# Second norm and router logits inside the scan loop, an inverse permutation by one-hot products, and expert tiles that gather their rows and scatter to the output

**Profile.** The page is one execution under the profiler, slowest core; times in us unless marked ns, Lnnn a source line. Parts: engine busy times, 40 slices in busy tenths (PEclk is TensorE's granted clock), DMA queues, the critical chain, the costliest instruction groups (busy, mean ns, idle before and its releaser), DMA issues.

```text
span 3543.3 us, 44609 instructions
## 1 busy us (share of the span) xinstructions
PE 2942.6 (83%) x10606; PEld 1833.4 (52%) x10607; DVE 2772.5 (78%) x2416; ACT 2112.8 (60%) x5070; POOL 2783.8 (79%) x1663
## 2 busy tenths in 40 slices
PE   3888888888888888888888888888888646199995
PEld 2555555555555555555555555555554345066663
DVE  0899999999999999999999999999999951022224
ACT  2777777777777777777777777777776511022221
POOL 0999999999999999999999999999999801611111
PEclk6999999999999999999999999999999955599997
DMA  6433333333333333333333333333333160221103
GB/s 163 164 127 118 118 118 117 124 129 127 118 118 119 118 118 123 121 118 121 127 129 120 121 127 130 119 117 118 117 111 112 52 186 13 74 58 53 45 27 126
DMA packets 102268, 395.23 MB, mean 112 GB/s; under 512 B 10549, under 2 KB 71775, under 8 KB 85135
## 3 DMA queue, kind: packets, MB, share of 16 engines
q1 hardware_dynamic: 96351, 383.10, 32.3%
q0 software_dynamic: 5744, 10.56, 0.9%
HBM read 352.50 MB, written 41.12 MB: 111 GB/s over the span
## 4 chain that ended last, share of the span: by engine, by line
PE 32%; DVE 25%; issue 20%; POOL 16%; ACT 3%; DMA 1%; SPq 1%; DVEq 1%; POOLq 0%; ACTq 0%
DVE da_ps L1088 18%; POOL dbu_s L580 9%; PE up_ps L1013 7%; PE misc L871 6%; DVE dbu_s L1088 5%; PE y_ps L918 5%; POOL hp L591 4%; PE dn_ps L1033 3%; PE y_ps L913 2%; POOL sorted_x L630 2%; PE misc L894 2%; POOL delta L553 2%; ACT da_ps L763 2%; PE up_ps L978 1%; PE y_ps L930 1%
## 5 line engine op out<-in xcount | busy, mean ns | idle before, releaser
L580 POOL TENSOR_TENSOR dbu_s<-b_all,du 128x822 f32<-128x822 f32 x1024 | 1805.7, 1792 | 3.8 <-DMA b_all<-bc_rows 3.8
L763 ACT ACTIVATE da_ps<-delta,a_neg 128x274 f32<-128x274 f32 x3072 | 1344.0, 480 | 564.6 <-DVE hc L1099 498.5
L1088 DVE TENSOR_TENSOR_SCAN da_ps<-da_ps,dbu_s 128x825 f32<-128x825 f32 x704 | 1314.5, 1867 | 160.2 <-ACT da_ps L763 160.2
L918 PE MATMUL y_ps<-hc,ident 128*128 128x512 f32 (+1 forms) x2816 | 1118.9, 522 | 299.5 <-DVE hc L1099 298.0
L918 PEld LDWEIGHTS y_ps<-hc,ident 128*128 128x128 f32 x2816 | 499.2, 189 | 821.8 <-DVE hc L1099 426.4
L1099 DVE TENSOR_TENSOR hc<-da_ps,c_all 128x822 f32<-128x822 f32 x704 | 713.8, 1014 | 73.8 <-DVE da_ps L1088 0.5
L591 POOL TENSOR_TENSOR hp<-dbu_s,c_all 128x822 f32<-128x822 f32 x320 | 571.5, 1786 | 75.3 <-DVE dbu_s L1088 67.9
L1088 DVE TENSOR_TENSOR_SCAN dbu_s<-da_ps,dbu_s 128x825 f32<-128x825 f32 x320 | 597.0, 1866 | 2.8 <-ACT da_ps L763 2.8
L913 PE MATMUL y_ps<-hp,ident 128*128 128x512 f32 (+1 forms) x1280 | 493.9, 508 | 0.0
L637 POOL DMA_INDIRECT token_y<-ys,tok_u x76 | 72.6, 955 | 349.1 <-DVE ys L1235 339.6
L913 PEld LDWEIGHTS y_ps<-hp,ident 128*128 128x128 f32 x1280 | 242.4, 189 | 199.5 <-issue 153.5
(11 more groups left out here) (136 smaller groups left out, 2653.5 us busy)
## 6 DMA issues: line engine op xcount, KB each, us to landing
b_all<-bc_rows SPq DMA_DIRECT2D x64, 2192.0 KB, 8.4
c_all<-bc_rows SPq DMA_DIRECT2D x64, 2192.0 KB, 8.4
xt<-in_patches SPq DMA_DIRECT2D x32, 591.0 KB, 3.7
w_s<-in_w SPq DMA_DIRECT2D x3, 3072.0 KB, 35.1
sorted_x<-zero_s SPq DMA_DIRECT2D x1, 7334.0 KB, 36.2
xs<-sorted_x SPq DMA_DIRECT2D x76, 96.5 KB, 1.9
h<-h_s SPq DMA_DIRECT2D x32, 222.8 KB
hres<-h SPq DMA_DIRECT2D x32, 222.8 KB
```

The source lines that it names most:

```text
L580: gp.tensor_tensor(dbu_s[:, u % SLOTS, :, 1:LP], b_all[k][:, n:n + 1, :].to_broadcast([128, J, L]), du[:, k, :, :], ALU.mult).then_inc(dbu ...
L763: e = act.activation(da_ps[:, u % 2, LP * j + 1:LP * j + LP], delta[:, k, j, :], ACT.Exp, scale=a_neg[:, J * k + j, n:n + 1])
L918: mm = pe.matmul(y_ps[:, a:b], ident[:, :], hc[:, (dve_units(0, u) + 2 * ND * p) % RING, a:b], start=False, stop=last)
L1088: dve.tensor_tensor_scan(o, a, b, 0.0, ALU.mult, ALU.add).then_inc(scan_ok, 1)
```

**Old kernel.**

| | us |
|---|---|
| median of three runs | 3548.02 (3547.88 to 3548.78) |
| the profiled execution, its time | 3545.04 |
| its span | 3543.3 |
| busy: TensorE, VectorE, ScalarE, GpSimd | 2942.6, 2772.5, 2112.8, 2783.8 |
| busy in 86.6 us of the loop (1000 to 1086.6): TensorE, VectorE, ScalarE, GpSimd | 76.23, 80.91, 62.36, 83.04 |
| first exponentials of the loop | 99.1 |
| last scan of the loop starts | 2834.9 |
| busy TensorE in 3300 to 3400 (expert tiles) | 100.00 |
| granted clock of TensorE: in the loop (250 to 3100), 2935 to 2970, 3300 to 3400 | 0.96, 0.50, 1.00 |

**Task.**

```python
h = tok(x, conv_w, conv_b, cls_token, pos_emb)            # 16x16 patches -> 192
h = concatenate([h, txt], axis=1)                          # (32, 274, 192)
h = h + mamba(layernorm(h))     # in_proj, conv of 3, SiLU, scan in both directions, gate, out_proj
x2 = layernorm(h)
route = softmax(x2 @ router_w + router_b)                  # (.., 8)
max_prob, max_ind = max(route), argmax(route)
out = zeros_like(x2)
for e in range(8):
    xe = where(max_ind == e, x2, 0)
    oe = (silu(xe @ w1[e]) * (xe @ w2[e])) @ w3[e]         # 192 -> 512 -> 192
    out = out + where(max_ind == e, oe, 0)
h = h + out.astype(bfloat16) * max_prob
```

**Change tried.**

- Norm and logits: `h0` is reloaded into the right half of a two-part row `xh` (normed row, residual row). After the output projection ScalarE norms the rows within the next batch's units (`LN2_AT`), TensorE transposes them ("s") and multiplies by the router's weights ("l"), and the rows go to DRAM as rows of 384 numbers. The logits lie as 96 columns of up to 99 tokens instead of 69 of 128.
- Routing ends in an inverse permutation: for each of the 96 columns GpSimd makes a one-hot matrix of the row in the tile, VectorE two of the tile, scaled by token number and by probability, and a product sums them in PSUM to the token and probability of each slot.
- An expert tile gathers its rows by an indirect transfer, VectorE adds the scaled result to the residual, and an indirect transfer scatters it to the output. `sorted_x`, `token_y` and the last pass are gone. The tiles are unrolled.
- Expert weights load during the last batch's scans, into the space of b_all, c_all and dbu_s.
- Set-up: no zero fill of `sorted_x`, ScalarE starts with the embedding before the weights are in, and the constants are made at the start.

```diff
-                (8, "e", 0, 0), (9, "e", 1, 0), (11, "dt", 0, 0), (12, "bc", 0, 0),
+                (7, "s", 0, 0), (8, "e", 0, 0), (9, "e", 1, 0), (10, "s", 1, 0), (11, "dt", 0, 0), (12, "bc", 0, 0),
...
+        LN2_AT = {9: (0, 2), 10: (2, 3), 21: (3, 4), 27: (4, 6), 28: (6, 9), 29: (9, 10), 30: (10, 11), 31: (11, 12)}
+        LN2_OPS = 12
...
-            sp.wait_ge(zero_ok, 2)
-            sp.dma_start(sorted_x.rearrange("(t p) d -> p t d", p=128),
-                         zero_s[:, :].unsqueeze(1).to_broadcast([128, NX, D + 1])).then_inc(zero_out, 16)
...
+            def store_xh(b, p):
+                sp.wait_ge(ln2, LN2_OPS * b + LN2_OPS)
                 for t in range(3):
+                    sp.dma_start(xh_d[bass.ds(L * b + OFF[t], ROWS[t]), :], xh[p][0:ROWS[t], t, :]).then_inc(xh_out[p], 16)
...
+            for k, (dst, src) in enumerate(((w1_s, w1), (w2_s, w2))):
+                sp.wait_ge(dbu_ok, UN * (B - 1) + NS * k + NS)
+                sp.wait_ge(hc_full, dve_units(B - 1, NS * k + NS))
+                sp.wait_ge(hp_full, pool_units(B - 1, NS * k + NS))
+                sp.dma_start(dst, src).then_inc(w3_in, 16)
+                if k == 0:
+                    store_xh(B - 2, 0)
+            sp.wait_ge(scan_ok, UN * B)
+            sp.dma_start(w3_s, w3).then_inc(w3_in, 16)
+            store_xh(B - 1, 1)
...
-            for t in range(NT):
-                gp.indirect_dma_start(sorted_x, bass.IndirectOffsetOnAxis(ap=slot_u[:, t:t + 1], axis=0),
-                                      xn2[:, t, :], None).then_inc(scat, 16)
...
+            for c in range(NT):
+                if c >= RQ:
+                    gp.wait_ge(inv_ok, c - RQ + 1)
+                gp.tensor_scalar(pick_row[c % RQ][:, :], cols[:, :], row_f[:, c:c + 1], None, ALU.is_equal)\
+                  .then_inc(row_ok, 1)
+
+            def gather(t):
+                if t >= NXS:
+                    gp.wait_ge(o_ok, t - NXS + 1)
+                gp.indirect_dma_start(xs[t % NXS][:, :], None, xh_d,
+                                      bass.IndirectOffsetOnAxis(ap=idx_u[:, t:t + 1], axis=0)).then_inc(xs_in[t % NXS], 16)
+
+            def scatter(t):
+                gp.wait_ge(o_ok, t + 1)
+                if t > 0:
+                    gp.wait_ge(o_out[(t - 1) % NOS], 16 * ((t - 1) // NOS) + 16)
+                gp.indirect_dma_start(out, bass.IndirectOffsetOnAxis(ap=idx_u[:, t:t + 1], axis=0),
+                                      o_s[t % NOS][:, :], None).then_inc(o_out[t % NOS], 16)
...
-            act.wait_ge(w2_in, 16 * W2_DMAS)
             act.preload_act_table_set("natural_log_exp_and_others")
-            act.activation(a_neg[:, :, :], alog[:, :, :], ACT.Exp).then_inc(set2, 1)
-            act.wait_ge(set2, SET2)
+            act.wait_ge(clear1, 6)
...
+            def norm2(b, p, a, z, o_last):
...
+                    elif op < 4:
+                        t = op - 1
+                        act.wait_ge(ln2, c + 1)
+                        act.activation(junk[0:ROWS[t], t, :], xh[p][0:ROWS[t], t, D:2 * D], ACT.Square,
+                                       bias=mean[0:ROWS[t], t:t + 1], accum_out=lst2[0:ROWS[t], 2, t:t + 1]).then_inc(ln2, 1)
...
+                elif kind == "l":
+                    pe.wait_ge(misc_free, s_ready)
+                    for t in range(3):
+                        for h in range(2):
+                            mm = pe.matmul(m[0:ROWS[t], E * t:E * t + E], x2T[:, h, OFF[t]:OFF[t] + ROWS[t]], rw_s[:, h, :],
+                                           start=(h == 0), stop=(h == 1), skip_group_check=True)
...
+            for c in range(NT):
+                pe.wait_ge(row_ok, c + 1)
+                pe.wait_ge(tile_ok, c + 1)
+                pe.matmul(inv_ps[:, 0:2 * NX], pick_row[c % RQ][:, :],
+                          pick_tile[c % RQ][:, :, :].rearrange("p a t -> p (a t)"),
+                          start=(c == 0), stop=(c == NT - 1)).then_inc(inv_ok, 1)
...
+                    dve.scalar_tensor_tensor(o_s[v % NOS][:, :], ys[v % 2][:, :], prob_s[:, v:v + 1],
+                                             xs[v % NXS][:, D:2 * D], ALU.mult, ALU.add).then_inc(o_ok, 1)
```

More of the change, by code:

```diff
@@ L52, in early_fusion_kernel @@
         ident = sb(top, "ident", [128, 128])
-        zero_s = sb(top, "zero_s", [128, D + 1])
+        zero_s = sb(top, "zero_s", [128, D])
+        lg = sb(top, "lg", [128, NT, E])
+        tri = sb(top, "tri", [128, 128])
+        ones = sb(top, "ones", [128, 128])
+        cols = sb(top, "cols", [128, 128])
+        tok1 = sb(top, "tok1", [128, NT])
+        dummy1 = sb(top, "dummy1", [128, 1])
+        outside = sb(top, "outside", [128, 3])
+        prio = sb(top, "prio", [128, E])
+        start_f = sb(top, "start_f", [1, NX])
+        rb_s = sb(top, "rb_s", [128, E])
+        xh = [sb(top, f"xh{p}", [R0, 3, 2 * D]) for p in range(2)]
         s2c = ExitStack()
@@ L113, in early_fusion_kernel @@
         yg = sb(s2, "yg", [128, J, L])
+        rows_bc = [sb(s2, f"rows_bc{k}", [128, 2, NS, L]) for k in range(2)]
+        b_all = [rows_bc[k][:, 0, :, :] for k in range(2)]
+        c_all = [rows_bc[k][:, 1, :, :] for k in range(2)]
+        dbu_s = sb(s2, "dbu_s", [128, SLOTS, J, LP])
         ps2 = ExitStack()
@@ L123, in early_fusion_kernel @@
         s3 = ExitStack()
[L124 to L136, removed]
+        w1_s, w2_s = [rows_bc[k][0:DH, :, :, :].rearrange("p a n l -> p (a n l)")[:, 0:2 * E * HID]
+                      .rearrange("p (a e h) -> p a e h", a=2, e=E) for k in range(2)]
+        w3_s = dbu_s[:, :, :, :].rearrange("p s j t -> p (s j t)")[:, 0:HC * E * D].rearrange("p (c e d) -> p c e d", c=HC, e=E)
         lt = sb(s3, "lt", [128, NT, E])
@@ L141, in early_fusion_kernel @@
         onehot = sb(s3, "onehot", [128, NT, E])
[L142 to L145, removed]
+        place = sb(s3, "place", [128, NT, E])
+        cnt = sb(s3, "cnt", [128, E, NT + 1])
+        keep = sb(s3, "keep", [128, E, NT + 1])
         cum = sb(s3, "cum", [128, E, NT + 1])
@@ L149, in early_fusion_kernel @@
         ends = sb(s3, "ends", [128, E + 1])
-        prio = sb(s3, "prio", [128, E])
         slot_f = sb(s3, "slot_f", [128, NT])
-        slot_u = sb(s3, "slot_u", [128, NT], u32)
-        start_f = sb(s3, "start_f", [1, NX])
+        slot_i = sb(s3, "slot_i", [128, 3, NT], i32)
+        row_f = sb(s3, "row_f", [128, NT])
+        tile_f = sb(s3, "tile_f", [128, NT])
         texp = sb(s3, "texp", [1, NX])
         texp_i = sb(s3, "texp_i", [1, NX], i32)
[L156 to L159, removed]
+        RQ = 8
+        pick_row = [sb(s3, f"pick_row{n}", [128, 128]) for n in range(RQ)]
+        pick_tile = [sb(s3, f"pick_tile{n}", [128, 2, NX]) for n in range(RQ)]
+        empty = sb(s3, "empty", [128, NX])
+        idx_f = sb(s3, "idx_f", [128, NX])
+        idx_u = sb(s3, "idx_u", [128, NX], u32)
+        prob_s = sb(s3, "prob_s", [128, NX])
+        NXS = 6
+        NOS = 3
+        xs = [sb(s3, f"xs{n}", [128, 2 * D]) for n in range(NXS)]
         xsT = [sb(s3, f"xsT{p}", [DH, 2, 128]) for p in range(2)]
@@ L164, in early_fusion_kernel @@
         ys = [sb(s3, f"ys{p}", [128, D], bf16) for p in range(2)]
-        yr = sb(s3, "yr", [128, NT, D], bf16)
+        o_s = [sb(s3, f"o_s{n}", [128, D]) for n in range(NOS)]
         s3.close()
@@ L172, in early_fusion_kernel @@
         ps3.close()
[L173 to L177, removed]
+        rank_ps, cnt_ps, inv_ps = up_ps[:, 0, :, :], up_ps[:, 1, :, :], dn_ps
+        assert NH * E <= 512 and 2 * NX <= 512
         w1_in = sem("w1_in")
@@ L214, in early_fusion_kernel @@
         gated = sem("gated")
[L215 to L223, removed]
-        wr_in = sem("wr_in")
[L225 to L230, removed]
+        xh_out = [sem(f"xh_out{p}") for p in range(2)]
+        consts = sem("consts")
+        pad_out = sem("pad_out")
+        ln2 = sem("ln2")
+        wr_in = sem("wr_in")
         route = sem("route")
+        mark_ok = sem("mark_ok")
         rexp = sem("rexp")
         rank_ok = sem("rank_ok")
-        scat = sem("scat")
-        xs_in = [sem(f"xs_in{p}") for p in range(2)]
+        row_ok = sem("row_ok")
+        tile_ok = sem("tile_ok")
+        inv_ok = sem("inv_ok")
+        idx_ok = sem("idx_ok")
+        xs_in = [sem(f"xs_in{n}") for n in range(NXS)]
         xsT_ps = sem("xsT_ps")
@@ L341, in is_unit @@
             return not isinstance(i, int) or 0 <= i < B
[L343 to L348, removed]
         def all_batches(eng, body):
             body(0, 0, 0)
-            with eng.Fori(0, (B - 4) // 2) as g:
+            body(1, 1, 0)
+            with eng.Fori(1, (B - 4) // 2) as g:
+                body(2 * g, 0, g)
                 body(2 * g + 1, 1, g)
-                body(2 * g + 2, 0, g + 1)
-            for i in range(B - 3, B):
+            for i in range(B - 4, B):
                 body(i, i % 2, i // 2)
[L359 to L378, removed]
         @block.sync
@@ L473, in _ @@
```

(155 more changed lines are left out.)

390 lines of the change are left out of this document (153 added, 237 removed), and 2 rows, old and new, of the table USES.

**Predicted.** It took GpSimd and VectorE to share the scan loop's limit and TensorE to bound the expert tiles; 3548 + 15 - 25 - 139 - 39 = 3360 us, range 3320 to 3410 us.

**Effect.** Run time went down by 5.6%.

The changed kernel takes 3350.05 us (median of 4 runs, 3349.62 to 3351.50) against 3547.95 for the kernel before; the ratio is 0.9444 with a 95% interval of 0.9431 to 0.9457, so it is 5.6% faster. The forecast was 3360 us.

A forecast was written before the change was run, and what follows sets the result against it.

The forecast's parts named there:

- The loop: Scan loop: added norm and copies mostly absorbed by ScalarE and TensorE, costing 0.5 us a batch, 15 us in all.
- Set-up: Before the loop: zero fill (28.9 us) and store of h0 (8.8 us) leave SyncE's queue; 25 of 38 us booked as saved.
- The last scan to the experts: Last store of h1 to first expert product: 241 us replaced by 102, a saving of 139 us.
- a later mark: The last store of h1 (2847.4 us), from which the forecast counted 241 us to the first expert product.
- The one-hot products: Routing after the loop: 96 TensorE products of 152 columns at 0.61 us, 58 us, the new tail's longest piece.
- The expert tiles: Expert stage: stays bound by TensorE at 5.4 us a tile, GpSimd's two indirect transfers needing about 2 us.
- The end: After the last expert product: 45.6 us shrink to 6 for a product, its combination and one scatter, saving 39 us.
- the way to 3558 us: Expert tiles: gather and scatter waits set 8 us pace instead of 5.4, adding 198 us; chance of slower 0.03.
- The four terms: Whole kernel: loop +15 us, set-up -25, last store of h1 to first expert product -139, end -39.

**Why the prediction was right, and where a step of it missed.**

The forecast was 3360 us and the kernel took 3350.05, 197.9 us less than before. The main cause is the place of the second norm and the router's logits. Run as a stage of their own they had kept all else waiting: from the last scan's start to the taking up of the logits it was 139.0 us, with the store and reload of the rows, 69 tiles of statistics on VectorE and 69 of transposes and products on TensorE at a granted clock of 0.50, the lower level of 1.2 GHz. Inside the scan loop they run on ScalarE and TensorE, which the loop leaves free for some 24 and 10 us of 86. Only the last batches' share is left behind the loop, and the stretch is 21.2 us, 117.8 less, for 11.0 us more in the loop. The rest is the set-up (29.4 us), the one-hot products and one gather in place of 69 scatters (27.4 us, from 92.2 to 64.8) and the missing last pass (31.4 us). A run tested the place: the same operations put behind the loop, one batch after another, in an otherwise unchanged copy of the changed kernel, took 3583.7 us, 233.6 more than with them inside. That is more than the place gained here, as this form needs 248 us up to the logits and the old one 139.

Point by point:

- **The loop, +15 us forecast, +11.0 measured.** The forecast took 0.5 us a batch for the added work. The batches outside the hardware loop bear that out: they take 86.14 us, against 85.64 with norm and logits left out and 85.55 before the change. What the forecast did not have is VectorE's stop where the hardware loop jumps back. It was about 2.1 us, 13 times, in the kernel before, where it made a pair of batches 0.5 us longer; with norm and logits in the loop it is gone. With them left out it is about 3.2 us, 12 times, and makes a pair 1.5 us longer, so that this loop was 4.9 us longer without norm and logits than with them. Why the stop differs no run isolates.
- **Set-up, -25 us forecast, -29.4 measured.** The forecast counted the zero fill and the store of h0 behind it and kept part back for the weights. The weights were in by about 15 us (the first product with them is made at 15.4), in time for all but a few microseconds. And the fill was not to blame alone: with it put back the kernel took 3349.4 us, no more than without. With the first norm's wait for the store of h0 put back as well it took 3383.1, ScalarE standing still for 31.05 us. The Trainium skill, "DMA: Bandwidth & Descriptors", section "Queues, rings and completion order", says that on each DMA engine the descriptors of a queue are consumed in ring order; the trace of that last run agrees, as the fill, issued at 11.25 us, landed 39.0 us later, and the small store of h0 issued behind it at 42.4 us let ScalarE go on only at 52.1, just after that.
- **The last scan to the experts, -139 us forecast from a later mark, -146.0 measured.** From the end of the output projection to the first expert product it is 95.0 us, where the forecast had 102; from the last store of h1 it had been 241.0. Norm and logits of the last batch were taken at 11 us and took 8.7 (2829.1, the last of the output projection, to 2837.7), the routing steps at 25 and took 21.5, gather and transposes at 8 and took 7 (2917.3 to 2924.1). All are right to a few microseconds.
- **The one-hot products, 58 us forecast, 56 measured, and the wrong engine.** The forecast reckoned TensorE's time from a product of 512 columns at half clock, 0.61 us a column of tokens. TensorE was granted a mean clock of 0.94 there, 0.50 up to 2865 us and 1.00, the upper level of 2.4 GHz, from 2870 on, and it waited for GpSimd, whose one-hot matrices of 128 x 128 follow one another at 0.58 us. With one of VectorE's two matrices a column left out the stage still took 56 us, so GpSimd is enough to set the pace; VectorE's two need the same 0.58 us. This is the step that failed, and the sum came out by coincidence. The forecast never priced GpSimd's or VectorE's part, a clear omission. The Trainium skill, "SBUF — State Buffer", section "SBUF: two separate sides", describes a port pair that VectorE in some modes and GpSimd take from one another for a whole instruction; no run here shows it at work, and GpSimd's pace was 0.58 us with one VectorE operation a column as with two.
- **The expert tiles, no change forecast, +0.9 us measured.** TensorE is busy 100.00 of 100 us in both kernels. Gather and scatter, about 1 us each on GpSimd, fit under the 5.4 us of a tile, so the way to 3558 us that the forecast named did not open.
- **The end, -39 us forecast, -31.4 measured.** This is the mis-sized term. The forecast left 6 us for one last scatter, as it took the last down product on the chain of waits for the last of all; two more tiles' products follow it, in the kernel before (at 3498.4 and 3500.6 us) as now. So three scatters are outstanding, each waits for the landing of the one before, and they start 3.1 us apart (3335.29, 3338.38, 3341.53); the last one's issue and landing and the finish bring it to 14.2 us.

The four terms missed by -4, -4, -7 and +8 us, and the expert tiles by +1, together -6 to -7 with the rounding. The total missed by -10, as the medians lie 197.9 us apart and the spans of the two profiled executions 194.9.

**What to carry to other kernels.**

Before a stage is made faster, see whether its operations fit into the idle time of engines in a long loop ahead of it: here the loop grew by 11.0 us and the stage behind it shrank by 117.8. An experiment that moves such work back should keep its old form, or it prices the form as well. When a slow transfer stands in a queue, look for who waits for what lies behind it, since taking out that one wait may be worth as much as taking out the transfer. Price a new stage on every engine that takes part in it, the slowest in elementwise work first, and count at the end of a kernel how many transfers still have to follow one another.

**What the runs showed of the hardware that was not expected.**

- GpSimd's comparisons of 128 x 128 elements followed one another at 0.58 us, with VectorE making two small matrices beside each or one (their median durations were 0.60 and 0.63 us).
- In the stage of one-hot products, with TensorE busy 51 of 58 us on matrices of 152 columns, the mean granted clock was 0.94: 0.50 at first, with TensorE busy 3.00 of 3 us from 2862 on, and 1.00 later, with TensorE busy 18.04 of 20 us. With norm and logits run behind the loop it was busy 41.6 of 100 us with small products and at 0.50 throughout; in the kernel before it stood at 0.50 from 2935 to 2970 us though busy all of that time, on transposes and products of 8 columns. The windows:

```profile
2859.00:2917.00 58.00, 51.15 (x192) 30.58 (x192) 57.72 (x200) 0.00 (x0) 56.09 (x96) 0.94 0.00 1
...
2862.00:2865.00 3.00, 3.00 (x13) 2.60 (x11) 3.00 (x11) 0.00 (x0) 3.00 (x6) 0.50 0.01 3
...
2880.00:2900.00 20.00, 18.04 (x69) 10.28 (x70) 20.00 (x70) 0.00 (x0) 20.00 (x35) 1.00 0.01 1
```

```profile
2850.00:2950.00 100.00, 41.60 (x252) 37.22 (x252) 0.00 (x0) 67.30 (x252) 0.00 (x0) 0.50 0.22 60
```

- At a hardware loop's jump VectorE stood still for 3.1 to 3.4 us with nothing that the profile shows to wait for, 12 times in each of two kernels, and not at all in the changed kernel, which differs from one of them by norm and logits in the loop (ScalarE busy 65.8 instead of 62.6 us in 85.9). The stop made a pair of batches 1.5 to 1.7 us longer.
